# 24 matmuls ahead of the first score, and the second mask's conversion and count in one VectorE instruction

### Which function is being tuned?

```python
x = x + tanh(g_xattn[0]) * xattn(layernorm(x), ctx, ctx, mask)
x = x + tanh(g_ffn[0]) * ffn(layernorm(x))

def xattn(query, key, value, mask):
    q, k, v = query @ qw.T + qb, key @ kw.T + kb, value @ vw.T + vb   # then split into heads
    scores = einsum('bhqd,bhkd->bhqk', q * DH ** -0.5, k)
    scores = where(mask[:, None] == 0, -1e9, scores)
    return merge(einsum('bhqk,bhkd->bhqd', softmax(scores), v)) @ ow.T + ob
...
def ffn(x):  # 8 experts, the best 2 by sigmoid(x @ gate_w + bias), and a shared one; exact gelu
```

### What does the change do?

- `keep_clock(24, ring[:, 1, :])` stands ahead of the first score chunk, behind a wait for all four query stores: 24 matmuls of 128x128 into a bank that is not in use yet.
- The second mask's conversion moves from behind chunk 7 to behind chunk 12 and the first merged maximum. It also writes its row sums, so that ScalarE's count of the second mask goes.
- `make_any_row(1)` moves behind the first exponential, `spread_any(1)` behind chunk 15 (its four `keep_clock` matmuls go), and `make_any(1)` behind chunk 14.
- ScalarE's count had also made the mask copy of pair 1; GpSimd makes it now, and both of its copies for pairs 1 to 3 come behind `weigh_queries` of the second sequence.
- The third chunk beside a unit moves from units 0 and 1 to units 1 and 3.

```diff
--- before.py
+++ after.py
@@ -55,6 +55,7 @@
 LO_BY_POOL = (1, 3, 5)
 SCALE_AFTER = (4, 6, 8, 11, 13, 15)
 BESIDE_AHEAD = 2
+FILL = 24
 NPROB = 3
 NDOWN = 4
 LAG = 3
@@ -316,15 +317,18 @@
                 nc.scalar.activation(k_raw[:, chunk(c)], k1_bank[c][:, 0:width(c)], ACT.Identity,
                                      bias=k_bias).then_inc(s["k1_stored"], 1)
 
-            def count_masked(b, p):
-
-                act.wait_ge(s["mask1_made" if b else "mask0_made"], 1)
-                nc.scalar.activation(keys[MROW:ROWS, b, p, 0:NK], keys[MROW:ROWS, b, 0, 0:NK], ACT.Copy,
-                                     accum_out=masked[MROW:ROWS, b:b + 1]).then_inc(s["mask_counted"], 1)
+            def count_masked0(p):
+
+                act.wait_ge(s["mask0_made"], 1)
+                nc.scalar.activation(keys[MROW:ROWS, 0, p, 0:NK], keys[MROW:ROWS, 0, 0, 0:NK], ACT.Copy,
+                                     accum_out=masked[MROW:ROWS, 0:1]).then_inc(s["mask_counted"], 1)
 
             def make_any_row(b):
 
-                act.wait_ge(s["mask_counted"], b + 1)
+                if b:
+                    act.wait_ge(s["mask1_made"], 1)
+                else:
+                    act.wait_ge(s["mask_counted"], 1)
                 act.wait_ge(s["early_loaded"], 16)
                 nc.scalar.activation(any_row[MROW:ROWS, b, :], row_mask[MROW:ROWS, :], ACT.Copy,
                                      scale=masked[MROW:ROWS, b:b + 1]).then_inc(s["any_row_done"], 1)
@@ -344,7 +348,7 @@
             act.wait_ge(s["first_loaded"], 16)
             store_k0_hi(0)
             store_k0_hi(1)
-            count_masked(0, HP - 1)
+            count_masked0(HP - 1)
             make_any_row(0)
             store_queries(0)
             store_queries(1)
@@ -353,8 +357,6 @@
                 store_v(0, c)
             for c in range(NCH):
                 store_k1(c)
-            count_masked(1, 1)
-            make_any_row(1)
             for c in range(NCH - 1):
                 store_v(1, c)
             nc.scalar.activation(tanh_g[:, :], gates[0:T, :], ACT.Tanh).then_inc(s["gates_tanh"], 1)
@@ -377,6 +379,8 @@
                     act.wait_ge(s["pv_done"], u - NPROB + 1)
                 nc.scalar.activation(probs[:, u % NPROB, :, :], st[:, u % 2, :, 0:UW],
                                      ACT.Exp).then_inc(s["exps_done"], 1)
+                if u == 0:
+                    make_any_row(1)
                 if u in SCALE_AFTER:
                     scale_weights(SCALE_AFTER.index(u))
 
@@ -489,8 +493,8 @@
                     pe.wait_ge(k0_placed[c], 64)
                 if g == CHUNKS:
                     pe.wait_ge(k1_placed, 64)
-                    pe.wait_ge(mask1_copied, 1)
-                    pe.wait_ge(s["mask_counted"], B)
+                if g in (CHUNKS + NCH, CHUNKS + 2 * NCH):
+                    pe.wait_ge(mask1_copied, (g - CHUNKS) // NCH)
                 if g == 1:
                     pe.wait_ge(s["queries_stored"], 4)
                 if g == HP - 1:
@@ -598,14 +602,13 @@
 
             for i in range(BESIDE_AHEAD):
                 beside(i)
+            pe.wait_ge(s["queries_stored"], 4)
+            keep_clock(FILL, ring[:, 1, :])
             for g in range(HALF_CHUNKS + 2):
                 score_chunk(g)
                 beside(g + BESIDE_AHEAD)
                 if g == HALF_CHUNKS:
                     turn_max(0)
-            pe.wait_ge(s["any_done"], 1)
-            keep_clock(4, pv)
-            spread_any(1)
             g = HALF_CHUNKS + 2
             for u in range(2 * B * UNITS):
                 score_tiles(u)
@@ -615,10 +618,12 @@
                     fold_bias()
 
 
-                for i in range(3 if u < 2 else 2):
+                for i in range(3 if u in (1, 3) else 2):
                     if g < B * CHUNKS:
                         score_chunk(g)
                         g += 1
+                    if i == 1 and u == 0:
+                        spread_any(1)
                     if i == 0 and u >= 2:
                         weigh_values(u - 2)
                 if u % UNITS == UNITS - 2 and u // UNITS + 1 < 2 * B:
@@ -793,11 +798,12 @@
                 read_max(g)
                 if g % HALF_CHUNKS == HALF_CHUNKS - 1:
                     merge_max(g // HALF_CHUNKS)
-                if g == 7:
+                if g == HALF_CHUNKS:
                     dve.wait_ge(mask_loaded[1], 16)
-                    nc.vector.tensor_scalar(keys[MROW:P, 1, 0, 0:NK], mask_raw[MROW:P, 1, :], 0.0, None,
-                                            ALU.is_equal).then_inc(s["mask1_made"], 1)
-                if g == HALF_CHUNKS + 1:
+                    nc.vector.tensor_scalar(keys[MROW:P, 1, 0, 0:NK], mask_raw[MROW:P, 1, :], 0.0, 0.0,
+                                            ALU.is_equal, ALU.add,
+                                            accum_out=masked[MROW:P, 1:2]).then_inc(s["mask1_made"], 1)
+                if g == HALF_CHUNKS + 2:
                     make_any(1)
                 if g in (2 * HALF_CHUNKS + 6, 3 * HALF_CHUNKS + 6):
                     sum_heads(g // HALF_CHUNKS - 2)
@@ -951,13 +957,15 @@
                                         ALU.subtract).then_inc(s["k1_lo_made"], 1)
             pool.wait_ge(s["zero_set"], 1)
             pool.wait_ge(s["k1_lo_made"], NCH)
-            pool.wait_ge(s["mask1_made"], 1)
-            nc.gpsimd.tensor_copy(keys[MROW:ROWS, 1, 2:HP, 0:NK],
-                                  keys[MROW:ROWS, 1, 0:1, 0:NK].to_broadcast([NR, 2, NK])).then_inc(mask1_copied, 1)
-            pool.wait_ge(mask1_copied, 1)
             weigh_queries(1, 0, HP, s["qrs_a_made"])
             weigh_queries(1, HP, PAIRS, s["qrs_made"])
             pool.wait_ge(s["qrs_made"], B)
+            pool.wait_ge(s["mask1_made"], 1)
+            nc.gpsimd.tensor_copy(keys[MROW:ROWS, 1, 1, 0:NK], keys[MROW:ROWS, 1, 0, 0:NK]).then_inc(mask1_copied, 1)
+            pool.wait_ge(mask1_copied, 1)
+            nc.gpsimd.tensor_copy(keys[MROW:ROWS, 1, 2:HP, 0:NK],
+                                  keys[MROW:ROWS, 1, 0:1, 0:NK].to_broadcast([NR, 2, NK])).then_inc(mask1_copied, 1)
+            pool.wait_ge(mask1_copied, 2)
             for p in (HP, HP + 2):
                 nc.gpsimd.tensor_copy(keys[MROW:ROWS, 1, p:p + 2, 0:NK],
                                       keys[MROW:ROWS, 1, 0:1, 0:NK].to_broadcast([NR, 2, NK]))\
```

### Where does the old version spend its time?

How to read it: one execution, slowest core, us unless ns; L and a number is a source line. 1 busy time by engine, 2 the same in 40 slices (tenths; PEclk the granted TensorE clock), 3 DMA queues, 4 the chain that set the end, 5 groups by cost and what they waited for, 6 DMA issues and landing times.

```text
span 90.9 us, 2614 instructions; the slowest of 8 cores (87.6 to 90.9 us)
## 1 busy us (share of the span) xinstructions
PE 76.4 (84%) x1067; PEld 58.7 (65%) x1067; DVE 68.0 (75%) x150; ACT 55.9 (62%) x102; POOL 57.9 (64%) x47
## 2 busy tenths in 40 slices
PE   5944992599939889999999999999998589999940
PEld 5923782577828546666667666777777479988830
DVE  4636674357999699879997999559836777997961
ACT  4102499025969845799888989985850059995000
POOL 7404007991899599989996699999999201435000
PEclk9999999958999999999999999999999999999997
DMA  1899999999769999100724706420000000000001
GB/s 43 112 272 235 368 200 196 229 206 278 287 159 224 202 204 370 41 19 0 227 88 160 238 0 216 153 99 0 7 0 0 0 7 0 0 7 0 0 0 25
DMA packets 5221, 11.08 MB, mean 122 GB/s; under 512 B 593, under 2 KB 2865, under 8 KB 5210
## 3 DMA queue, kind: packets, MB, share of 16 engines
q1 hardware_dynamic: 5066, 10.85, 46.2%
q10 hardware_dynamic: 144, 0.07, 0.3%
HBM read 7.79 MB, written 0.06 MB: 86 GB/s over the span
## 4 chain that ended last, share of the span: by engine, by line
PE 59%; DVE 19%; DMA 13%; issue 3%; SPq 3%; ACT 1%; ACTq 0%
PE ring L500 13%; PE pv L553 11%; PE st L533 9%; DMA keys<-k_pair 8%; DVE max_part L763 6%; PE st L651 6%; DMA ctx_in<-in_ctx 5%; PE ring L668 4%; PE st L423 3%; PE st L414 3%; DVE w_raw L807 2%; SPq L266 2%; DVE keys L798 2%; PE pv L668 2%; PE misc L668 2%
## 5 line engine op out<-in xcount | busy, mean ns | idle before, releaser
L763 DVE TENSOR_REDUCE max_part<-ring 112x1 f32<-112x512 f32 (+1 forms) x48 | 31.1, 677 | 6.0 <-PE ring L500 5.9
L378 ACT ACTIVATE probs<-st 128x896 f32<-128x896 f32 x24 | 21.9, 916 | 5.8 <-PE st L533 5.6
L500 PE MATMUL ring<-keys,qrs 121*112 121x512 f16 (+1 forms) x48 | 19.3, 406 | 5.1 <-DMA keys<-k_pair 2.7
L982 POOL TENSOR_TENSOR w_pair<-w_raw,w_pair 128x1024 f16<-128x1024 f32 x9 | 19.6, 2174 | 0.7
L553 PE MATMUL pv<-probs,v_ext 128*32 128x112 f32 (+1 forms) x384 | 14.2, 265 | 0.1
L533 PEld LDWEIGHTS st<-qrs,keys 121*128 121x128 f16 x192 | 11.6, 101 | 3.0 <-issue 0.9
L533 PE MATMUL st<-qrs,keys 121*128 121x112 f16 x192 | 13.5, 213 | 0.0
L500 PEld LDWEIGHTS ring<-keys,qrs 121*112 121x112 f16 x48 | 6.3, 133 | 9.5 <-issue 5.1
L980 POOL CAST w_pair<-w_raw 128x1024 f16<-128x1024 f32 x9 | 10.2, 1138 | 1.6 <-ACT w_raw L335 1.4
L553 PEld LDWEIGHTS pv<-probs,v_ext 128*32 128x32 f32 (+1 forms) x384 | 8.6, 109 | 3.9 <-issue 3.1
L934 POOL COPY keys<-keys 57x3000 f16<-57x3000 f16 x2 | 5.4, 2683 | 6.1 <-DVE qrs L751 6.0
(11 more groups left out here) (130 smaller groups left out, 115.4 us busy)
## 6 DMA issues: line engine op xcount, KB each, us to landing
w_raw<-in_w SPq DMA_DIRECT2D x9, 512.0 KB, 3.8
keys<-k_pair SPq DMA_DIRECT2D x4, 375.0 KB, 6.6
keys<-k_pair SPq DMA_DIRECT2D x8, 128.0 KB, 5.5
mask_raw<-in_mask SPq DMA_DIRECT2D x2, 375.0 KB, 7.0
ctx_in<-in_ctx SPq DMA_DIRECT2D x1, 750.0 KB, 9.9
ctx_in<-in_ctx SPq DMA_DIRECT2D x2, 256.0 KB, 5.3
keys<-k_pair SPq DMA_DIRECT2D x4, 119.0 KB, 4.8
late<-in_late SPq DMA_DIRECT2D x1, 287.0 KB, 7.4
```

The source lines that it names most:

```text
L378: nc.scalar.activation(probs[:, u % NPROB, :, :], st[:, u % 2, :, 0:UW], ACT.Exp).then_inc(s["exps_done"], 1)
L500: nc.tensor.matmul(ring[0:QW, g % 2, 0:width(c)], qrs[0:ROWS, b, p, :, :].rearrange("r h q -> r (h q)"), keys[0:ROWS, b, p, chunk(c)], sta ...
L763: nc.vector.tensor_reduce(max_part[:, b * PAIRS + p, c:c + 1], ring[0:QW, g % 2, 0:width(c)], AX.X, ALU.max).then_inc(s["max_read"], 1)
L982: nc.gpsimd.tensor_tensor(w_pair[:, e, :, 1, :], w, w_pair[:, e, :, 0, :], ALU.subtract).then_inc(s["w_split"], 1)
```

### How fast was the old version?

| | before |
|---|---|
| time, median of 3 (lowest to highest) | 93.83 us (92.83 to 94.1) |
| the profiled execution: its own time / its slowest core's span | 92.72 / 90.9 us |
| spans of cores 0 to 7 | 87.9, 90.9, 88.3, 88.6, 90.0, 87.7, 89.8, 87.6 us |
| granted TensorE clock of cores 0 to 7 | 1.000, 0.974, 0.999, 0.952, 0.981, 1.000, 0.962, 0.994 |
| core 1, busy: PE / DVE / ACT / POOL | 76.4 / 68.0 / 55.9 / 57.9 us |
| core 1, 17.0 to 21.5 us: PE / DVE / ACT busy, granted clock | 4.50 / 2.77 / 0.60 us, 0.62 |
| core 0, the same stretch | 3.78 / 4.47 / 3.76 us, 1.00 |
| core 3, 9.0 to 14.0 us: granted clock | 0.50 |
| chain of waits that ended last, shares of the span | PE 59%, DVE 19%, DMA 13% |

### Faster or slower?

The kernel now needs 2.4% more time.

| | before | after |
|---|---|---|
| time, median (lowest to highest) | 93.56 us (92.83 to 94.10) | 96.12 us (95.65 to 97.38) |
| ratio to before, 95% interval | | 1.024 (1.015 to 1.032) |
| profiled execution: its own time / its slowest core's span | 92.72 / 90.9 us | 96.07 / 94.3 us |
| spans of all cores | 87.6 to 90.9 us | 92.0 to 94.3 us |
| granted clock 17.0 to 21.5 us, by core | 0.62 to 1.00 | 1.00 on all |

A forecast was written before the change was run, and what follows sets the result against it. The slowest core sets the time: core 1 at 90.9 - 1.7 - 0.5 + 0.9 = 89.6 us, core 6 near 90.7 us becoming slowest, so little gain (0.2 to 1.3 us). Forecast 93.0 us, range 91.6 to 94.5.

The forecast's parts named there:

- some 0.9 us come back there: Before the second-last division: GpSimd's later mask copies delay the last weight loads, whose scaling VectorE does; cost 0.9 us.
- The 1.7 us for the keepers: Core 1, before the first scores: 24 matmuls fill TensorE's idle time and should hold its clock, saving 1.7 us.
- 1.3 us forecast: Cold core 3, without idle time before its first score, and core 6: the 24 matmuls are pure delay, 1.3 us.
- The 0.5 us for the later conversion: Conversion (1.71 us) leaves the way to the first merged maximum; 0.5 us credited, from short idle times and one chunk fewer.
- My worst case: Keepers on cold cores run at half clock (2.6 us), late weight loads hold the last division 1.5 us more: 96 us.

### Why was the prediction wrong?

I predicted 93.0 us and no clear difference (range 91.6 to 94.5); the kernel took 96.12 us against 93.56, a ratio of 1.024 (1.015 to 1.032).

**The main cause.** The change makes GpSimd 3.9 to 6.6 us later (5.2 us in the mean), by the start of its first weight split on each core, since it now waits for the second any-key result with nothing to do (5.50 us on core 0) and makes its two mask copies (1.43 and 2.69 us) only then. Its last expert-weight splits therefore run over the second layer norm. Small VectorE steps there are held until the GpSimd instruction that is running ends: 0.58, 0.94 and 1.97 us instead of 0.2 us on the slowest core, where before only one was held, for 0.58 us. The way from the projection to the first expert matmul grew from 4.05 us on every core to 5.96 us in the mean, TensorE idled 3.50 us instead of about 1 us on the slowest core, its clock fell to 1.2 GHz, and its next 72 matmuls took 6.34 us instead of 3.87 us. Against the slowest core before, the slowest core reads its projection 1.97 us earlier (67.29 against 69.26 us), then loses 2.85 us in the layer norm and 2.46 us in those matmuls: 3.34 of the 3.4 us by which the span grew, in one execution of each. With the conversion and the two copies put back, and all else of the change kept, the kernel took 93.54 us (ratio 0.989, 0.978 to 1.0006) and every core was back at 4.05 us. With the one change that the last split waits for the layer norm, that stretch fell to 3.7 to 4.05 us and no core lost its clock, though the split then held up the routing and the lowest time was 93.87 us. With only GpSimd's copy put behind in the old kernel, it lost 1.3% (0.4 to 2.2%).

**The step that failed: "that is 4 us more ahead of the weight splits, and so of the last weight loads ...: some 0.9 us come back there".** This priced the later GpSimd by one thing, the late loads. The lateness was seen, and its size (4 us) lay at the low end of the 3.9 to 6.6 us measured. I followed it into one consumer, the weight load that VectorE scales, and priced only that. That wait was real: on three cores TensorE idled 1.4 to 1.6 us ahead of the first projection matmul, 0.76 us in the mean of eight. But with a fifth buffer, which starts the last loads earlier, VectorE waited for no load and nothing was gained (lowest 95.92 us against 95.65), as the layer norm behind it grew to 6.8 to 6.9 us on seven cores. What I left out is that GpSimd's instructions have a cost for VectorE merely by when they run. The trace before held the sign of it: one layer-norm step took 0.58 us where its like took 0.22, and it ended at 71.14 us, with GpSimd's last split at 71.13 us. The Trainium skill, "SBUF — State Buffer", section "Who interferes with whom", says that a VectorE instruction with two SBUF inputs contends with a GpSimd instruction that reads SBUF, and that the one that comes second is blocked for the whole of the other. The trace agrees: the steps held for up to 1.97 us have two SBUF tensor inputs, and those with one, on 112 single numbers, took 0.15 us beside a running split.

**The clock of TensorE behind the layer norm** was in no term. In the profiled executions of all eight kernels, no core whose layer-norm stretch was at most 4.06 us lost its clock in the matmuls behind it (39 cores), and 21 of the 25 cores with 5.3 us or more did; the other four kept it behind 1.9 to 2.6 us of idle time. The fall costs 1.0 to 2.5 us in those 72 matmuls (4.84 to 6.34 us against 3.87). That it follows from the wait is shown by those rows and by both runs that took the blocking of the layer norm away. The kernel has 40 keepers in this wait already (2.39 us on the slowest core); more of them were not tried.

**The 1.7 us for the keepers: the clock was right, the gain wrong.** The forecast was that 24 matmuls in the wait for the keys keep the clock up and save 1.7 us on the slowest core. The clock drop at 17 us went away on every core, yet with the keepers alone added to the old kernel the ratio was 1.002 (0.995 to 1.009), and the changed kernel without them took 95.85 us, no more than with them. With them alone, TensorE on two cores ran into the next missing piece of the keys, idled 2.2 to 2.6 us, and the clock fell there (0.81 from 21.5 to 30.4 us). On a core that was cold before and had no idle time, the first score came 1.05 us later, as I had feared (1.3 us forecast); on another such core it was 0.30 us. Which cores are cold isn't fixed: from 9.0 to 14.0 us cores 3 and 6 were at 0.50 before, and cores 1 and 3 after.

**The 0.5 us for the later conversion** of the second mask came, and was paid back. The mean first score tile came at 26.9 to 27.4 us in the four profiled kernels with the late conversion, also in the one without keepers (27.11 us), and at 28.1 to 28.7 us in the four with the early one, also in the one that keeps all of the change but the late conversion and GpSimd's late copies (28.34 us). So the front gained some 1.2 us, by the conversion and not by the keepers. But the conversion then stands on VectorE's way to the next maxima: between the first score tile and the first projection matmul TensorE idled 1.7 to 1.8 us for maxima on all eight cores after the change (1.22 us of it at once, behind the conversion, on core 0), against 0.7 us on seven of eight before. Nothing of the gain was left at the first projection matmul: 65.76 us against 65.89 us on the latest core.

**My worst case** (96 us) had about the right time, by luck, with the wrong reasons: keepers at half clock, where the 24 took 1.50 to 1.51 us on every core, and a still later load, which wasn't what the time hung on.

### What carries over to other kernels?

An engine that looks idle enough has a place in time: when work on GpSimd moves later, list everything of it that will now overlap with a chain of small VectorE steps, not only who waits for its results. A small VectorE step that takes several times its like, and ends within some 0.03 us of a GpSimd instruction, is likely held by it. Hide work in the gap where an engine waits anyway; here the mask copies had been free in GpSimd's wait, and one copy of 2.68 us moved behind it cost 1.3% of the kernel.

Filling one idle gap of TensorE keeps its clock only as far as the next gap, as on two cores here: look for that one first. And work moved off one chain lands on another: the conversion left the way to the first score tile and held up the chunks behind it.

### What did the runs show of the hardware that was not expected?

- The hold reaches tensor_scalar too: with the last split put behind the layer norm, one on 112x8 numbers took 1.84 us and ended with that split (76.84 against 76.81 us), where the same step took 0.17 us before; on 112x1 numbers tensor_scalar took 0.15 us beside a running split. The same section of "SBUF — State Buffer" in the Trainium skill lists tensor_scalar among the operations that can enter a mode with two ports, when the operands allow it, and those contend as well; the trace agrees for the wider one.
- VectorE and GpSimd had fallen into step in the kernel before: on all eight cores the last split ended 1.8 to 1.9 us after the projection was read, whatever the core's own delay (spans of 87.6 to 90.9 us). It was so, too, on all cores with the keepers alone and with the conversion and copies put back. With GpSimd's copy put behind, six of eight cores fell into the same step again and lost nothing in the layer norm.
